# Causal attention: q projected with the head's dimension on the partitions instead of transposed, its weights in one buffer

## The chip, the cores and the metric

The kernel runs on one core of a Trainium2 chip. The metric is the device time of one execution in microseconds (us), the median of several runs. The engines are TensorE (PE in the profile; PEld is its weight load), VectorE (DVE), ScalarE (ACT), GpSimd (POOL) and SyncE (SP), which issues the transfers.

## The reference, cut to what matters

The kernel computes two pre-norm layers on x of 4 x 256 tokens of width 256: a windowed attention, a feed-forward layer with 4-bit weights, a selective scan, and then a block of grouped causal attention followed by experts. The change is in the causal attention alone, with NH = 32 heads, KVH = 4 key/value heads, HD = 128:

```python
h = rmsnorm(x, ln1_w)
q, k, v = rope(heads(h @ Wq, 32)), rope(heads(h @ Wk, 4)), heads(h @ Wv, 4)
# rope: x1, x2 = halves of a head;  [x1*cos - x2*sin, x1*sin + x2*cos]
scores = einsum('bqhd,bkhd->bhqk', q, repeat(k, 8)) / sqrt(128)
attn = softmax(where(causal, scores, -1e9))
o = einsum('bhqk,bkhd->bqhd', attn, repeat(v, 8)).reshape(B, S, 32 * 128) @ Wo
x = x + o
```

Products whose inputs carry full precision are made of three products of rounded parts: each operand is split into a high part (`_h`) and a low part (`_l`, the rest), and `product` (L70) issues low x high, high x low and high x high (L73, L74, L75).

## The kernel before

`causal_attention` (L1507) works group by group (g, a key/value head and its 8 query heads), and in a group batch entry by batch entry (b, 4 of them). A step s is one head of one batch entry: 32 steps to a group, 128 in all. I write r for s modulo 8, and call the 8 steps of one b a block. The order of the work is written out in `schedule` (L1613 on) and each engine runs its own part of that same list, in order; semaphores join them. In step n TensorE computes the scores of step n+1, transposes the probabilities of n-2 (`turn_probs`), multiplies n-3 by the values (`values`) and n-4 by the output weights (`project_out`). Between them come, for the block ahead: k and v projection at r=2 (`kv`), the projection of four q heads m at r=3 and 4 (first four heads, i=0 and 1) and at r=6 and 7 (the other four), the transposes of k at r=5 (`turn_k`) and of q at r=6, 7 and, a block later, r=1, 2 (`turn_q`).

q is projected with tokens on the partitions: call i of `q` takes 128 tokens, a stationary tile of x, and moves four heads' weights (512 columns), 6 matmuls in all, into bank i. VectorE rotates it (`rope`, L1797 on): one product of 512 columns with the cosine (L1802) and two of 256 columns on all partitions with the sine (L1805), GpSimd adds both (L1760) into `qr`. TensorE then transposes two heads a call, four 128x128 transposes (L1929) into one bank, ScalarE copies out q_0 (the first 128 tokens of each head, plain) and q_h (the others, rounded) at L1703 and L1704, and VectorE subtracts to get q_l (L1829). The scores of tokens 0 to 127 are one plain product (L1949), those of 128 to 255 a split one.

In each step VectorE does, in this order: the reciprocal of the sums (L1856), mask and maxima of the next step's scores (`peak`, L1841, L1845), pt_l (L1851, signals p_lo), turn_q or turn_k, ot_l (L1860), once a block z (L1871), and last the rotation. TensorE's `turn_probs` waits for p_lo of the step before. ScalarE does exp (L1720), the copies of the probabilities (L1726, L1727), then q and k, then ot_h (L1731).

The weights of each group are loaded into `early` by SP and split by ScalarE (L1685) and GpSimd (L1744) in 9 pieces at every second step from s=6, kv first, then q, then o, into two alternating buffers for each of wq, wkv, wo. The stage's norm runs in two halves; the second (`norm_rest`: transposes L199, ScalarE's L208 and z L1697, VectorE's L160) stands in `FIRST` behind the two first turn_q.

Of the kernel before, what the change touches and what calls it, by code (L numbers as in the profile page):

```python
# [17 lines left out]
F32 = mybir.dt.float32  # L18
# [59 lines left out]
class Norm:  # L78
# [6 lines left out]
    def __init__(self, core, tag, sb, eps, weight=None, twice=None, rms=False, plain=None, z=None, banks=(0, 1, 2, 3)):  # L85
# [3 lines left out]
        self.own = sem(f"{tag}_stats_written")  # L89
# [12 lines left out]
    def begin(self, dve):  # L102
        self.count = Count(dve, self.own)
        self.scale = self.rs if self.twice is None else self.rs2
# [111 lines left out]
class Core:  # L216


    def __init__(self, nc, ctx):
# [4 lines left out]
        self.norm_vars = self.norms = 0  # L224
        sb = lambda name, shape, dt: ctx.enter_context(nc.sbuf_tensor(name, shape, dt))
# [1262 lines left out]
class AttentionWeights:  # L1488
# [9 lines left out]
    def load(self, sp, g):  # L1498
        wq, wk, wv, wo = self.given
        for to, src in ((self.wkv[:, :, 0:HD1], wk.rearrange("(k p) n -> p k n", p=P)[:, :, ds(g * HD1, HD1)]),  # L1500
                        (self.wkv[:, :, HD1:], wv.rearrange("(k p) n -> p k n", p=P)[:, :, ds(g * HD1, HD1)]),
                        (self.wq, wq.rearrange("(k p) n -> p k n", p=P)[:, :, ds(g * REP1 * HD1, REP1 * HD1)]),
                        (self.wo, wo.rearrange("(h p) n -> p h n", p=P)[:, ds(g * REP1, REP1), :])):
            sp.dma_start(to, src).then_inc(self.loaded, 16)


def causal_attention(core, z, ln1_w, weights_in, consts):  # L1507
# [10 lines left out]
    with scope:  # L1518
# [7 lines left out]
        tables = sb("rope1", [P, 2, 2, 2, HD1], F32)  # L1526
# [3 lines left out]
        qr = sb("qr", [P, 2, QC], F32)  # L1530
# [3 lines left out]
        q_0 = sb("q1_0", [P, 2, QB, P], F32)  # L1534
# [24 lines left out]
        qk_turned = sem("d_qk_turned")  # L1559
        qk_hi = sem("d_qk_high")  # L1560
        qk_lo = sem("d_qk_low")
# [24 lines left out]
        def turn_index(g, m, c):  # L1586
            return 20 * g + 5 * (m // 2) + ((1, 2), (3, 4))[m % 2][c]

        def k_turn_index(g, b):
            return 20 * g + 5 * b  # L1590
# [11 lines left out]
        PIECES = KD * 2 + 1 + REP1 // 2  # L1602

        def weight_piece(n):

            if n == 0:
                return wkv_h, wkv_l, wkv_raw, 0, KD, slice(0, 2 * HD1)
            if n <= 2 * KD:
                half, k = (n - 1) // KD, (n - 1) % KD
                return wq_h, wq_l, wq_raw, k, 1, slice(half * PIECE, (half + 1) * PIECE)  # L1610
            return wo_h, wo_l, wo_raw, 2 * (n - 2 * KD - 1), 2, slice(0, D)

        def schedule(g, first, end, last):  # L1613


            for n in range(first, end):
# [28 lines left out]
                if not last and 6 <= s < 6 + 2 * PIECES and s % 2 == 0:  # L1645
                    yield "weights", gg + 1, (s - 6) // 2

        FIRST = [("kv", 0, 0), ("q", 0, 0, 0), ("q", 0, 0, 1), ("turn_k", 0, 0), ("turn_q", 0, 0, 0),
                 ("turn_q", 0, 0, 1), ("norm_rest",), ("q", 0, 1, 0), ("q", 0, 1, 1), ("scores", 0, 0), ("peak", 0, 0)]
# [14 lines left out]
        with nc.Block() as block:  # L1664
            @block.sync
            def _(sp):
                with nc.allow_non_contiguous_dma(reason="a norm's weights"):
                    sp.dma_start(ln_w[:], ln1_w.rearrange("(k p) -> p k", p=P)).then_inc(loaded_c, 16)
                for n, name in enumerate(("cos1", "sin1")):
                    sp.dma_start(tables[:, 1, n, :, :], consts[name].rearrange("(t p) n -> p t n", p=P))\  # L1670
# [3 lines left out]
                with sp.Fori(1, KVH1) as g:  # L1674
                    sp.wait_ge(w_ready, 4 * g)
                    weights_in.load(sp, g)

            @block.scalar
            def _(act):
                def weights(g, piece):  # L1680

                    hi, _, raw, row, rows, cols = weight_piece(piece)
                    if piece == 0:
                        act.wait_ge(loaded_w, 64 * g + 64)
                    act.activation(hi[:, ds((g & 1) * raw.shape[1] + row, rows), cols], raw[:, row:row + rows, cols],  # L1685
                                   ACT.Copy).then_inc(w_hi, 1)

                for piece in range(PIECES):
                    weights(0, piece)
                act.wait_ge(loaded_c, 16 * 4)  # L1690
# [9 lines left out]
                def turn_q(g, m, c):  # L1700
                    act.wait_ge(qk_turned, turn_index(g, m, c) + 1)
                    bank = psum[:, TURNB, :].rearrange("p (h t n) -> p h t n", h=2, t=2)
                    act.activation(q_0[:, m % 2, 2 * c:2 * c + 2, :], bank[:, :, 0, :], ACT.Copy).then_inc(first_out, 1)  # L1703
                    act.activation(q_h[:, m % 2, 2 * c:2 * c + 2, :], bank[:, :, 1, :], ACT.Copy).then_inc(qk_hi, 1)  # L1704

                def turn_k(g, b):
                    act.wait_ge(qk_turned, k_turn_index(g, b) + 1)
                    act.activation(k_0[:, b % 2, :], psum[:, TURNB, 0:P], ACT.Copy).then_inc(first_out, 1)
                    act.activation(k_h[:, b % 2, :], psum[:, TURNB, 0:S], ACT.Copy).then_inc(qk_hi, 1)
# [23 lines left out]
                run(act, dict(turn_q=turn_q, turn_k=turn_k, kv=kv, softmax=softmax, turn_probs=turn_probs, values=values,  # L1733
# [3 lines left out]
            def _(pool):  # L1737
                def weights(g, piece):

                    hi, lo, raw, row, rows, cols = weight_piece(piece)  # L1740
                    where = ds((g & 1) * raw.shape[1] + row, rows)
                    src = raw[:, row:row + rows, cols]
                    pool.wait_ge(w_hi, PIECES * g + (piece + 1))
                    ins = pool.tensor_tensor(lo[:, where, cols], src, f(hi[:, where, cols]), ALU.subtract)  # L1744
                    if piece in (0, KD, 2 * KD, PIECES - 1):
                        ins.then_inc(w_ready, 1)

                weights(0, 0)
                norm.gpsimd(pool)
                pool.wait_ge(norm.normed, NT * norm.norms_before + TH)  # L1750
                for piece in range(1, PIECES):
                    weights(0, piece)

                def q(g, m, i):
                    pool.wait_ge(parts, q_index(g, m, i) + 1)
                    before = turn_index(g, m - 1, 1) if m else k_turn_index(g, 0) - 1
                    if not known(before, 0):
                        pool.wait_ge(qk_turned, before + 1)
                    slot = q_index(0, m, i) % 2
                    pool.tensor_tensor(qr[:, i, :], part_a[:, slot, :], part_b[:, slot, :], ALU.add).then_inc(roped, 1)  # L1760
# [16 lines left out]
                run(pool, dict(q=q, kv=kv, softmax=softmax, weights=weights))  # L1777

            @block.vector
            def _(dve):  # L1780
# [7 lines left out]
                dve.wait_ge(loaded_c, 16 * 4)  # L1788
                dve.tensor_scalar(tables[:, 0], tables[:, 1], HD1 ** -0.5, None, ALU.mult).then_inc(tables_own, 1)
# [7 lines left out]
                def rope(slot, src, kind, t, heads):  # L1797

                    cos, sin = ((tables[:, kind, n, t:t + 1, :] if t is not None else tables[:, kind, n, :, :])
                                .to_broadcast([P, heads, HD1]) for n in range(2))  # L1800
# [551 lines left out]
```

## Time and profile before

| what | us |
|---|---|
| median of 3 runs | 1177.41 |
| lowest, highest | 1174.01, 1184.52 |
| profiled execution | 1178.93 |
| its span, first to last instruction | 1177.1 |
| mean granted TensorE clock | 0.945 |

The profiled execution takes 1.8 us more than its span. In the rows below, a time line gives start and duration in us, the engine, the line, the operation with output and input names and the number merged; in brackets stands the idle time of the engine before it and what ended it. 1.0 of granted clock is 2.4 GHz, 0.5 is 1.2 GHz.

### The profile page before, as it was taken

The page shows a single profiled execution, that of the slowest core. Times are in us where ns is not written, and L with a number is a line of the kernel's source. Part 1 is how long each engine was busy: PE and PEld are TensorE (multiplying, and loading weights), DVE is VectorE, ACT ScalarE, POOL GpSimd, SP SyncE. Part 2 cuts the span into 40 slices and gives each one's busy share as a digit, 9 for nine tenths or more (in the row PEclk, how much of TensorE's full clock was granted, in tenths as well). Part 3 has the DMA queues.
Part 4 walks back from the last instruction along what each step waited for, and adds up shares of the span by engine and source line. Part 5 has one row for each costly group of instructions (what it writes and reads, how often), then busy time and mean ns, then how long its engine had stood idle before and what let it go on. Part 6 is the DMA issues. An engine that isn't in the chain of part 4 may idle for free. (4 is left out here: it accounts for less than half of the span.)

```text
span 1177.1 us, 22288 instructions
## 1 busy us (share of the span) xinstructions
PE 1065.7 (91%) x6799; PEld 924.7 (79%) x6799; DVE 814.2 (69%) x1988; ACT 632.4 (54%) x1899; POOL 591.4 (50%) x624
## 2 busy tenths in 40 slices
PE   3897888797799659999999999999979999999998
PEld 2676777586455349998999899999978888888887
DVE  7665575625888768788788788888876555555555
ACT  3454553425799636665666567666654333434342
POOL 5243121541777555664565467554534555555553
PEclk9788997798799879999999999999998999999999
DMA  8000000000324020020002000000011111111111
GB/s 248 1 1 1 1 18 1 16 1 25 120 78 147 12 80 2 2 82 2 3 2 82 3 2 2 2 1 1 2 30 34 47 43 50 41 52 40 53 40 50
DMA packets 44099, 41.74 MB, mean 35 GB/s; under 512 B 6161, under 2 KB 40049, under 8 KB 44001
## 3 DMA queue, kind: packets, MB, share of 16 engines
q1 hardware_dynamic: 42384, 39.54, 10.8%
q10 hardware_dynamic: 1616, 0.99, 0.3%
q8 instruction: 50, 0.82, 0.3%
q14 instruction: 49, 0.39, 0.1%
HBM read 39.40 MB, written 1.11 MB: 34 GB/s over the span
## 5 line engine op out<-in xcount | busy, mean ns | idle before, releaser
L2153 POOL TENSOR_TENSOR hid_l<-hid,hid_h 128x512 fp32r<-128x512 f32 x66 | 85.5, 1295 | 134.0 <-ACT hid_h L2122 134.0
L1760 POOL TENSOR_TENSOR qr<-r_part_a,r_part_b 128x512 f32<-128x512 f32 x64 | 82.4, 1287 | 118.0 <-DVE r_part_b L1805 117.9
L1774 POOL TENSOR_TENSOR prob<-prob,rden 128x128 f32<-128x128 f32 (+1 forms) x256 | 123.9, 508 | 22.9 <-DVE rden L1856 22.5
L2180 DVE TENSOR_TENSOR hid<-psum,silu 128x512 f32<-128x512 f32 x66 | 45.6, 691 | 125.1 <-ACT silu L2120 125.0
L1720 ACT ACTIVATE prob<-psum,neg_max 128x128 f32<-128x128 f32 (+1 forms) x256 | 105.3, 418 | 37.0 <-DVE neg_max L1845 30.2
L2172 DVE SCALAR_TENSOR_TENSOR x<-psum,weight,x 128x256 f32<-128x256 f32 x264 | 108.9, 475 | 0.0
L73 PE MATMUL psum<-xt_h,gu_l 128*128 128x512 f32 x264 | 105.9, 401 | 0.6 <-DVE xt_l L160 0.6
L75 PE MATMUL psum<-xt_h,gu_h 128*128 128x512 f32 x264 | 104.7, 397 | 0.0
L74 PE MATMUL psum<-xt_l,gu_h 128*128 128x512 f32 x264 | 104.3, 395 | 0.0
L2120 ACT ACTIVATE silu<-psum 128x512 f32<-128x512 f32 x66 | 39.4, 597 | 115.7 <-PE psum L75 115.7
L1296 POOL TENSOR_TENSOR drive<-u,b_all 128x1024 f32<-128x1024 f32 x32 | 75.5, 2362 | 42.3 <-DVE h L1412 20.8
L1412 DVE TENSOR_TENSOR_SCAN h<-psum,drive 128x512 f32<-128x512 f32 x64 | 76.4, 1214 | 12.3 <-ACT psum L1347 11.9
L73 PE MATMUL psum<-wo_h,ot_l 128*128 (+1 forms) x256 | 83.4, 326 | 0.2 <-DVE ot_l L1860 0.2
L1845 DVE TENSOR_REDUCE neg_max<-psum 128x1 f32<-128x128 f32 (+1 forms) x256 | 79.7, 353 | 4.4
L1726 ACT ACTIVATE pt<-psum 128x128 f32<-128x128 f32 x128 | 35.7, 279 | 87.1 <-PE psum L1959 84.3
L73 PE MATMUL psum<-wd_h,hid_l 128*128 128x256 f32 x264 | 74.7, 283 | 0.6 <-POOL hid_l L2153 0.6
L75 PE MATMUL psum<-wd_h,hid_h 128*128 128x256 f32 x264 | 74.7, 283 | 0.0
L74 PE MATMUL psum<-wd_l,hid_h 128*128 128x256 f32 x264 | 74.6, 283 | 0.0
L1802 DVE TENSOR_TENSOR r_part_a<-psum,rope 128x512 f32<-128x512 f32 (+1 forms) x80 | 50.8, 634 | 34.4 <-PE psum L75 34.2
L1478 PE MATMUL psum<-scaled,ident 128*128 128x512 f32 x128 | 71.7, 643 | 2.3
L74 PE MATMUL psum<-wo_l,ot_h 128*128 (+1 forms) x256 | 72.7, 284 | 0.0
L75 PE MATMUL psum<-wo_h,ot_h 128*128 (+1 forms) x256 | 72.6, 284 | 0.0
(279 smaller groups left out, 3613.7 us busy)
## 6 DMA issues: line engine op xcount, KB each, us to landing
b_all<-scan_b_rows SPq DMA_DIRECT2D x16, 512.0 KB, 3.8
early<-in_L_ffn_Wq_dram SPq DMA_DIRECT2D x4, 1024.0 KB, 5.1
early<-in_L_ffn_Wo_dram SPq DMA_DIRECT2D x4, 1024.0 KB, 7.5
raw<-in_L_ffn_Wg_dram SPq DMA_DIRECT2D x32, 128.0 KB, 2.1
raw<-in_L_ffn_Wu_dram SPq DMA_DIRECT2D x32, 128.0 KB, 2.3
raw<-in_L_ffn_Wd_dram SPq DMA_DIRECT2D x32, 128.0 KB, 2.3
x<-_attn_hidden_states_dram SPq DMA_DIRECT2D x8, 128.0 KB, 4.9
early<-in_L_ffn_w_up_q_dram SPq DMA_DIRECT2D x1, 1024.0 KB, 7.4
```

Of the source, the lines that this page charges most:

```text
L73: pe.matmul(out, ll, rh, start=start, stop=False, skip_group_check=shared)
L74: pe.matmul(out, lh, rl, start=False, stop=False, skip_group_check=shared)
L75: return pe.matmul(out, lh, rh, start=False, stop=stop, skip_group_check=shared)
L1296: pool.tensor_tensor(drive[:, k, :], u[:, k, :], b_all[:, n % BBUF, :], ALU.mult).then_inc(driven, 1)
L1412: dve.tensor_tensor_scan(h[:, k, cols], psum[:, DECAYB + i % 2, :], drive[:, k, cols], 0.0, ALU.mult, ALU.add).then_inc(scanned, 1)
L1478: pe.matmul(psum[:, YB[k] + half, :], core.ident[:], scaled[:, i % 4, :, :], start=n == 0, stop=n == NS - 1, skip_group_check=True).then_i ...
L1720: act.activation(prob[:, s % 4, cols], psum[:, SCOREB[s % 2], cols], ACT.Exp, bias=neg_max[:, s % 2, i:i + 1], accum_out=sums[:, s % 2, i: ...
L1760: pool.tensor_tensor(qr[:, i, :], part_a[:, slot, :], part_b[:, slot, :], ALU.add).then_inc(roped, 1)
L1774: ins = pool.tensor_tensor(at, at, rden[:, s % 4, i:i + 1].to_broadcast([P, (i + 1) * P]), ALU.mult)
L1845: ins = dve.tensor_reduce(neg_max[:, s % 2, i:i + 1], psum[:, SCOREB[s % 2], cols], AX.X, ALU.max, negate=True)
L2153: pool.tensor_tensor(hid_l[:, j, cols], hid[:, c, :], f(hid_h[:, j, cols]), ALU.subtract)\
L2172: dve.scalar_tensor_tensor(core.x[:, t, :], src, scale, core.x[:, t, :], ALU.mult, ALU.add)\
```

## The change

q is projected with the head's dimension (128) on the partitions: the stationary tile is a head's weights, x (256 tokens) moves; call i of `q` makes two heads for all 256 tokens, 12 matmuls of 256 columns. The rotation exchanges the halves of a head, which are now the halves of the partitions: the cosine product keeps 512 columns; each sine product reads 64 partitions, 512 columns, and writes the other 64. The tables for it (`q_tables`) are transposed once by TensorE at the stage's start, from the cosine table and a sine table with its halves exchanged (two more transfers), and scaled by VectorE. `turn_q` is gone; `split_q`, at r=1, 2, 5 and 6, has ScalarE round tokens 128 to 255 from SBUF into q_h and GpSimd subtract to get q_l. The plain q_0 is gone, the scores read `qr`, which is doubled. `wq_h` and `wq_l` hold one group: kv and o pieces are split at steps 6 to 14, q pieces at 21, 23, 25 and 27, the first of each half after the last projection that reads it. SP loads q apart from kv and o. The norms share one semaphore for VectorE's own counts.

```diff
-        wq_h, wq_l = (sb(f"wq_{n}", [P, 2 * KD, REP1 * HD1], F32R) for n in "hl")
+        wq_h, wq_l = (sb(f"wq_{n}", [P, KD, REP1 * HD1], F32R) for n in "hl")
...
+        WHEN = dict(zip((6, 8, 10, 12, 14, 21, 23, 25, 27), KV + O + Q))
...
                 if own and r in (1, 2):
-                    yield "turn_q", gg, 2 * b + 1, r - 1
+                    yield "split_q", gg, 2 * b + 1, r - 1
...
-                if more and r in (6, 7):
-                    yield "turn_q", *ahead(gg, 2 * b + 2), r - 6
+                if more and r in (5, 6):
+                    yield "split_q", *ahead(gg, 2 * b + 2), r - 5
...
             @block.scalar
+                    if kind == "q" and n % KD == 0 and not known(g, 1):
+                        act.wait_ge(projected, q_index(g - 1, 2 * B - 2 + n // KD, 1) + 1)
...
-                    act.activation(q_0[:, m % 2, 2 * c:2 * c + 2, :], bank[:, :, 0, :], ACT.Copy).then_inc(first_out, 1)
-                    act.activation(q_h[:, m % 2, 2 * c:2 * c + 2, :], bank[:, :, 1, :], ACT.Copy).then_inc(qk_hi, 1)
+                def split_q(g, m, i):
+                    act.wait_ge(roped, q_index(g, m, i) + 1)
+                    at = slice(2 * i, 2 * i + 2)
+                    act.activation(q_h[:, m % 2, at, :], qr[:, m % 2, at, P:S], ACT.Copy).then_inc(q_hi, 1)
...
             @block.gpsimd
+                def split_q(g, m, i):
+                    pool.wait_ge(q_hi, q_order(g, m, i) + 1)
+                    at = slice(2 * i, 2 * i + 2)
+                    pool.tensor_tensor(q_l[:, m % 2, at, :], qr[:, m % 2, at, P:S], f(q_h[:, m % 2, at, :]),
+                                       ALU.subtract).then_inc(q_lo, 1)
...
             @block.vector
-                    rope(q_index(0, m, i) % 2, psum[:, PROJB[i], :].rearrange("p (h n) -> p h n", h=QB), 0, i, QB)\
-                        .then_inc(parts, 1)
+                    cos, sin = (q_tables[:, n:n + 1, :].to_broadcast([P, 2, S]) for n in range(2))
+                    dve.tensor_tensor(a, src, cos, ALU.mult)
+                    for c in range(2):
+                        lo, hi = slice(c * HD1 // 2, (c + 1) * HD1 // 2), slice((1 - c) * HD1 // 2, (2 - c) * HD1 // 2)
+                        ins = dve.tensor_tensor(b[lo], src[hi], sin[hi], ALU.mult)
+                    ins.then_inc(parts, 1)
...
             @block.tensor
-                        ins = product(pe, bank, core.xt(k, slice(b * S + i * P, b * S + (i + 1) * P)),
-                                      (wq_h[:, where, cols], wq_l[:, where, cols]), k == 0, k == KD - 1)
+                    for j in range(2):
+                        head = m % 2 * QB + 2 * i + j
+                        for k in range(KD):
+                            cols = slice(head * HD1, (head + 1) * HD1)
+                            ins = product(pe, bank[:, j * S:(j + 1) * S], (wq_h[:, k, cols], wq_l[:, k, cols]),
+                                          core.xt(k, slice(b * S, (b + 1) * S)), k == 0, k == KD - 1)
...
-                def turn_q(g, m, c):
-                    index = turn_index(g, m, c)
-                    pe.wait_ge(roped, q_index(g, m, 1) + 1)
-                    pe.wait_ge(qk_lo, index)
-                    for hh in range(2):
-                        for i in range(2):
-                            head = 2 * c + hh
-                            ins = pe.transpose(psum[:, TURNB, hh * S + i * P:hh * S + (i + 1) * P],
-                                               qr[:, i, head * HD1:(head + 1) * HD1], core.ident[:])
```

## Rows read from the trace of the kernel before

**Rows 1.** The page, part 1: busy us, share of the span, instructions
```profile
PE 1065.7 (91%) x6799; PEld 924.7 (79%) x6799; DVE 814.2 (69%) x1988; ACT 632.4 (54%) x1899; POOL 591.4 (50%) x624
```

**Rows 2.** The windows view, the causal attention's stage: length, busy us of each engine
```profile
420.00:875.00 455.00, 440.08 (x3292) 414.51 (x3292) 363.46 (x1120) 290.17 (x1123) 249.10 (x364) 0.98 0.05 17
```

**Rows 3.** The time line of TensorE
```profile
427.60 0.65 PE L1929 MATMUL psum<-ident,qr 128*128 128x128 f32 x4 [2.57 <-POOL qr L1760]
...
430.02 1.67 PE L199 MATMUL psum<-ident,norm_y 128*128 128x128 f32 x8
...
559.21 0.48 PE L1949 MATMUL psum<-k,q 128*128 128x128 f32 x2 [2.18 <-ACT prob L1720]
...
564.46 0.38 PE L1949 MATMUL psum<-k,q 128*128 128x128 f32 x2
...
591.55 0.38 PE L1949 MATMUL psum<-k,q 128*128 128x128 f32 x2
...
594.73 0.52 PE L1959 MATMUL psum<-ident,prob 128*128 128x128 f32 x3
...
598.80 0.49 PE L1959 MATMUL psum<-ident,prob 128*128 128x128 f32 x3
...
599.69 0.28 PE L74 MATMUL psum<-pt_l,v_h 128*128 128x256 f32 x1
...
600.88 0.39 PE L73 MATMUL psum<-wq_h,xt_l 128*128 x1
...
602.27 0.39 PE L1949 MATMUL psum<-k,q 128*128 128x128 f32 x2
...
602.85 0.49 PE L1959 MATMUL psum<-ident,prob 128*128 128x128 f32 x3
...
603.29 0.28 PE L74 MATMUL psum<-pt_l,v_h 128*128 128x256 f32 x1
...
604.46 0.39 PE L1949 MATMUL psum<-k,q 128*128 128x128 f32 x2
...
605.36 0.52 PE L1959 MATMUL psum<-ident,prob 128*128 128x128 f32 x3 [0.16 <-DVE pt_l L1851]
...
610.08 0.28 PE L73 MATMUL psum<-wkv_h,xt_l 128*128 x1
...
611.51 0.39 PE L1949 MATMUL psum<-k,q 128*128 128x128 f32 x2
...
615.08 0.38 PE L1949 MATMUL psum<-k,q 128*128 128x128 f32 x2
...
618.65 0.38 PE L1949 MATMUL psum<-k,q 128*128 128x128 f32 x2
```

**Rows 4.** The time line of VectorE
```profile
602.47 0.69 DVE L1802 TENSOR_TENSOR r_part_a<-psum,rope 128x512 f32<-128x512 f32 x1 [0.64 <-PE psum L75]
603.08 0.75 DVE L1805 TENSOR_TENSOR r_part_b<-psum,rope 128x256 f32<-128x256 f32 x2
603.74 0.15 DVE L1856 RECIPROCAL rden<-sums 128x2 f32<-128x2 f32 x1
...
605.13 0.41 DVE L1860 TENSOR_TENSOR ot_l<-psum,ot_h 128x256 fp32r<-128x256 f32 x1
...
615.87 0.68 DVE L1802 TENSOR_TENSOR r_part_a<-psum,rope 128x512 f32<-128x512 f32 x1
```

**Rows 5.** Groups of instructions by line and form
```profile
L1829 DVE TENSOR_TENSOR q_l<-psum,q_h 128x256 fp32r<-128x256 f32 x64 | 26.7, 418 | 4.4 <-ACT q_h L1704 3.9
L1703 ACT ACTIVATE q<-psum 128x256 f32<-128x256 f32 x64 | 25.0, 390 | 4.2 <-PE psum L1929 4.2
L665 DVE CAST k_t<-psum 64x512 fp32r<-64x512 f32 x32 | 22.0, 687 | 12.0 <-PE psum L768 11.7
L1767 POOL TENSOR_TENSOR kr<-r_part_a,r_part_b 128x256 f32<-128x256 f32 x16 | 11.8, 738 | 58.0 <-DVE r_part_b L1805 58.0
```

**Rows 6.** The time line of VectorE in the windowed attention
```profile
162.53 1.38 DVE L665 CAST k_t<-psum 64x512 fp32r<-64x512 f32 x2
163.94 0.69 DVE L671 TENSOR_REDUCE neg_max<-psum 128x2 f32<-128x512 f32 x1
```

**Rows 7.** The windows view, columns as above; the last three are PEclk, DMA, GB/s
```profile
560.00:570.00 10.00, 9.99 (x67) 9.44 (x66) 6.85 (x22) 5.74 (x22) 4.12 (x7) 0.83 0.01 3
```

More of the change, by code:

```diff
@@ L88, in __init__ @@
         sem = core.sem
-        self.own = sem(f"{tag}_stats_written")
+        self.own = core.dve_own
         self.var_ready, self.rstd_ready, self.normed, self.turned, self.hi_ready, self.lo_ready = core.norm_sems
@@ L102, in begin @@
     def begin(self, dve):
-        self.count = Count(dve, self.own)
+        self.count = self.c.dve_count
+        self.count.eng = dve
         self.scale = self.rs if self.twice is None else self.rs2
@@ L1601, in causal_attention, with weight_piece, pieces_done @@
         PIECE = 512
[L1602 to L1611, printed above, removed]
+        KV, Q, O = [("kv", 0)], [("q", n) for n in range(2 * KD)], [("o", n) for n in range(REP1 // 2)]
+        PIECES = len(KV + Q + O)
+        WHEN = dict(zip((6, 8, 10, 12, 14, 21, 23, 25, 27), KV + O + Q))
+        def weight_piece(g, kind, n):
+            if kind == "kv":
+                return wkv_h, wkv_l, wkv_raw, (g & 1) * KD, 0, KD, slice(0, 2 * HD1)
+            if kind == "q":
+                return wq_h, wq_l, wq_raw, 0, n % KD, 1, slice(n // KD * PIECE, (n // KD + 1) * PIECE)
+            return wo_h, wo_l, wo_raw, (g & 1) * REP1, 2 * n, 2, slice(0, D)
+        def pieces_done(g, kind, n):
+            order = KV + Q + O if known(g, 1) else KV + O + Q
+            return PIECES * g + (order.index((kind, n)) + 1)
         def schedule(g, first, end, last):
@@ L1644, in schedule @@
                     yield "q", *ahead(gg, 2 * b + 3), r - 6
[L1645 to L1649, printed above, removed]
+                if not last and s in WHEN:
+                    yield "weights", gg + 1, *WHEN[s]
+        FIRST = [("kv", 0, 0), ("q", 0, 0, 0), ("q", 0, 0, 1), ("turn_k", 0, 0), ("split_q", 0, 0, 0),
+                 ("split_q", 0, 0, 1), ("norm_rest",), ("q", 0, 1, 0), ("q", 0, 1, 1), ("scores", 0, 0), ("peak", 0, 0)]
         def run(eng, does):
@@ L1731, in values @@
                     act.activation(ot_h[:, s % 2, :], psum[:, PVB, 0:S], ACT.Copy).then_inc(o_hi, 1)
-                run(act, dict(turn_q=turn_q, turn_k=turn_k, kv=kv, softmax=softmax, turn_probs=turn_probs, values=values,
+                run(act, dict(split_q=split_q, turn_k=turn_k, kv=kv, softmax=softmax, turn_probs=turn_probs, values=values,
                               weights=weights, norm_rest=norm_rest))
@@ L1775, in softmax @@
                     ins.then_inc(p_normed, 1)
-                run(pool, dict(q=q, kv=kv, softmax=softmax, weights=weights))
+                run(pool, dict(q=q, split_q=split_q, kv=kv, softmax=softmax, weights=weights))
             @block.vector
@@ L1872, in project_out @@
                         .then_inc(z_added, 1)
-                run(dve, dict(q=q, kv=kv, turn_q=turn_q, turn_k=turn_k, peak=peak, turn_probs=turn_probs,
+                run(dve, dict(q=q, kv=kv, turn_k=turn_k, peak=peak, turn_probs=turn_probs,
                               softmax=softmax, values=values, project_out=project_out, norm_rest=norm_rest))
@@ L1878, in _ @@
             def _(pe):
+                pe.wait_ge(loaded_c, 16 * 6)
+                for n, table in enumerate((tables[:, 0], swapped)):
+                    for t in range(2):
+                        ins = pe.transpose(psum[:, TURNB, n * S + t * P:n * S + (t + 1) * P], table[:, t, :], core.ident[:])
+                ins.then_inc(tables_turned, 1)
                 norm.tensor(pe, (0,))
@@ L1948, in scores @@
                     first, second = bank[:, 0:P], bank[:, P:BANDS]
-                    pe.matmul(first, q_0[:, m % 2, h % QB, :], k_0[:, b % 2, :], start=True, stop=True,
+                    pe.matmul(first, qr[:, m % 2, h % QB, 0:P], k_0[:, b % 2, :], start=True, stop=True,
                               skip_group_check=True)
@@ L1989, in norm_rest @@
                     norm.tensor(pe, (1,))
-                run(pe, dict(q=q, kv=kv, turn_q=turn_q, turn_k=turn_k, scores=scores, turn_probs=turn_probs,
+                run(pe, dict(q=q, kv=kv, turn_k=turn_k, scores=scores, turn_probs=turn_probs,
                              values=values, project_out=project_out, norm_rest=norm_rest))
```

160 lines of the change are left out of this document (81 added, 79 removed).

## The prediction

> **What bounds the kernel now.** I read the page first [rows 1]: TensorE is busy 91% of the span, no other engine over 70%. The change touches one stage only, causal attention, so next come the windows of that stage [rows 2]: from 420 to 875 us TensorE is busy 440 of 455 us, VectorE 363, ScalarE 290, GpSimd 249. That looks like a stage which pays for every TensorE instruction and for nothing else. The time lines correct this picture. The stage runs in steps, one head each; eight steps make a block (one batch entry), and r is the step's number in its block. In TensorE's time line [rows 3] the step at 602.27 (r=0: no projection, no transposes of q) takes 604.46-602.27 = 2.19 us, and its transposes of the probabilities (L1959) start 0.58 after the step. The blocks repeat: r=5 starts at 591.55 and again at 618.65, 27.10 us apart. And TensorE stands still at two places in each block: at r=1 L1959 comes 605.36-604.46 = 0.90 us after the step's start instead of 0.58, and at r=6 it comes 594.73-591.55 = 3.18 us after the start of r=5, where 2.19 + 0.22 for the transposes of k + 0.58 = 2.99 would do: stalls of 0.32 and 0.19 us. Both are the first transposes after a short step that follows a projection of q; the code makes them wait for p_lo, which VectorE signals with pt_l of the step before. VectorE's line [rows 4] shows why it is late: it can start the rotation of q only when TensorE has projected it (602.47), spends 603.74-602.47 = 1.27 us on it (L1802, L1805), and only then does reciprocal, mask, two maxima and pt_l, so that L1959 starts 605.36-603.74 = 1.62 us after the rotation's end. So there are two bounds: TensorE's own work, and behind each projection a chain through VectorE that is nearly as long.
>
> **TensorE, part by part.** Each turn_q (64 in all: 4 groups, 8 m, 2) goes with its four transposes. From the start of the probabilities' transposes to the second matmul (L74) of `values` it is 599.69-598.80 = 0.89 us with them and 603.29-602.85 = 0.44 without [rows 3]: 0.45 us each, 28.8 us in all. A projection of q keeps its columns but comes as 12 matmuls of 256 instead of 6 of 512. Six of 512 took 602.27-600.88 = 1.39; twelve of 256 (the k and v projection) took 611.51-610.08 = 1.43 [rows 3]. I charge 0.04 more, 2.6 us over 64. TensorE alone would gain 26.2 us, 1.63 us a block.
>
> **VectorE, part by part.** The subtraction q_l goes (0.418 us busy, about 0.33 of VectorE's pace) [rows 5]; it lay in steps r=1, 2, 6, 7 and moves to GpSimd. The rotation grows. The product with cosine stays 512 columns, 0.61 us from start to start [rows 4]. The two sine products are now each 512 columns on 64 partitions instead of 256 on 128. The price is per column and not per partition: a 64-partition copy of 512 columns took 687 ns, as the full ones do [rows 5, 6]. Without anything else the rotation is 0.61+0.60+0.66 = 1.87 us. But the nearest rows show one thing more. Two 64-partition copies of 512 columns, one on each half of the partitions, take 163.94-162.53 = 1.41 us from the first's start to that of the instruction behind them [rows 6], where two at 0.61 would take 1.22: changing the partition half costs about 0.1 us each time, as the overlap with the predecessor goes. In the new rotation three starts change half: the first sine product (it reads the upper half), the second, and the reciprocal behind. That gives 0.70+0.70+0.72 = 2.12 us. Bounds: 1.87 (no such cost with two inputs) and 2.27 (each change 0.15). I take 2.12, by rows 6.
>
> The Trainium skill says the same in a general form (VectorE: DVE Perf Modes, section "Two Vector instructions with no wait between them"): an instruction whose input or output starts in another quadrant of partitions than the last one in that memory waits until all earlier ones have finished. The trace agrees with its 0.1 us for one input; by that rule all three starts are held and the rotation is 2.12, without it 1.87.
>
> **Other engines.** ScalarE loses the copy q_0 (0.390 each, 64) [rows 5]; it is no bound and I count nothing. GpSimd gains 64 subtractions of 256 columns, by kr's row 0.738 us each, 47 us on 249 of 455 [rows 2, 5]; at about 65% it stays the second idlest engine. In the order written out, a pair of heads is split at the earliest one step after GpSimd has summed it and two steps before the scores read it, so I count nothing. Where weight pieces now fall into r=5 and r=7, one block a group, that margin thins: at worst one subtraction late at two places, 1.5 us a group, 4 in all. The weights of q in one buffer: their raw pieces come at steps 21 to 27 of a group, the first use is step 27 and the third piece step 30, so nobody waits; the transfers of the next group start when the last piece is split, 11 steps before the next use, over 30 us by the step's length. 0. The table of q is transposed while VectorE still computes statistics; the new transfers land in that time as well. 0.
>
> **The chain, worked out over one block.** New values, time 0 at the start of r=4; a step is 2.19, plus 1.43 with q or kv, plus 0.22 with turn_k (two transposes, half of 0.45). Behind a rotation's end the next L1959 starts at the earliest 1.62 later, and VectorE is free for the next rotation 1.72 later (603.74 to ot_l at 605.13, and its 0.33) [rows 4].
> - The rotation of r=3 starts at 0.74 (before: 615.87 against 615.08 [rows 3, 4]; the z addition and ScalarE's late exp precede it) and ends at 2.86. L1959 of r=5 could start at 3.62+0.58 = 4.20, must wait until 4.48: stall 0.28.
> - VectorE starts r=4's rotation at 4.58, ends at 6.70. TensorE starts r=6 at 4.48+1.61+0.22 = 6.31, L1959 would be 6.89, is 8.32: stall 1.43.
> - r=7 starts at 8.32+1.61+1.43 = 11.36, r=0 at 14.98. A rotation starts 0.20 behind its projection (602.47 against 602.27) or when VectorE is free: they run 11.56 to 13.68 and 15.40 to 17.52. L1959 of r=1 would be 17.75, is 19.14: stall 1.39.
> - r=2 at 20.75, r=3 at 24.37, r=4 again at 27.99.
> So 28.0 us a block against 27.10 now: the stalls grow from 0.5 to 3.1 us, which is more than the 1.63 that TensorE saves. The same recurrence with the old values gives 26.9, so the difference is 0.9 to 1.1; I take 0.95. There are 15 such blocks: +14 us. At the stage's start the two turn_q held up the second half of the norm (TensorE came to L199 only at 430.02, the first of them at 427.60 after a wait of 2.57 us [rows 3]); that can now come about 4 us sooner, of which longer rotations and ScalarE's z take back half: -2. The granted clock: in the stretch around the idle of 2.18 us at 559.2 TensorE was granted 0.83, part of the time at 1.2 GHz [rows 3, 7]; I add 1 us for a new stall that falls badly. Sum 14 - 2 + 1 = +13: 1178.9 + 13 = 1191.9 on the profiled execution (span 1177.1 and 1.8 around it), which is 1.5 above the median of the runs; on the median that is 1190.4, and I say 1190.5. The rivals below are on the median too.
>
> **Rivals.**
> - *VectorE's chain costs nothing, TensorE sets the time* (the other side, faster): -26.2 and -2, so 1149. For it: 97% busy in the stage. Against it: the two stalls already there, and the sum over a block. It decides if a 512-column product on 64 partitions takes the time of 256 columns; rows 5 and 6 say no. With a rotation of 1.27 the block would be 25.3.
> - *The two effects cancel*: with a rotation of 1.87 the same recurrence gives 27.0 a block, nothing in all, and -2 at the start: 1175. For it: the row on half changes is of copies, with one input.
> - *The stalls also take the clock*: 30 stalls of 1.4 us. After the 2.18 us stall, step and q took 564.46-559.21 = 5.25 us instead of 3.58, +1.7 [rows 3]. If half of the 30 did this, +25: 1215. Against it: 1.4 is well under 2.18, and the steady stage shows no stall between 0.3 and 2.18 that could tell. The Trainium skill (TensorE: Matmul & The Clock Gate, "Part 1: The HAM clock gate") has the gate follow how busy the engine was lately; how the trace bears on stalls of 1.4 us is open, so it stays a rival.
> - *GpSimd becomes late* in weight steps: 4 us in all, inside the forecast's own range.
>
> **How the numbers follow.** Forecast 0.45, cancel 0.25, TensorE alone 0.12, clock 0.18. The forecast's own range is 1184 to 1200 (rotation 2.05 to 2.27; 0.1 us of rotation moves a block by 0.39, the whole by 6). The range 1160 to 1210 leaves out most of the fast rival and the worst of the clock. A measurement here tells apart about 1%, 11.8 us: slower than 1189.2 holds 0.29 of the forecast's 0.45 and the clock's 0.18, in all 0.47; faster than 1165.6 holds the fast rival and 0.01, 0.13; the rest 0.40.
>
> **What would show it.** In the profile of the changed kernel: no L1929 transposes, a q projection of 1.43; sine products 64x512 with about 0.69 us each and starts 0.70 apart (1.87 or 2.12 decides between forecast and cancelling); stalls of 1.4 us before L1959 at r=6 and r=1, put down to DVE pt_l; blocks of 28.0 us; TensorE busy under 92% of the stage with VectorE near 86%. Wrong: blocks near 25.5, or stalls that name GpSimd's q_l, or a granted clock well under 0.94.

## The result and the profile after

The changed kernel takes 1194.35 us (median of 4 runs, 1190.3 to 1196.03), the kernel before in the same comparison 1176.88. The ratio is 1.0117, 95% interval 1.0081 to 1.0153: slower by a little over 1%. The profiled execution has a span of 1191.8 us against 1177.1.

The page's first part answers to [rows 1], the window of the stage, here given its own 468 us, to [rows 2]. Columns are as there: share of the span and instructions; length, busy time of PE, PEld, DVE, ACT, POOL, then granted clock, DMA share, GB/s.

```profile
PE 1043.6 (88%) x6931; PEld 916.3 (77%) x6931; DVE 838.2 (70%) x1924; ACT 620.0 (52%) x1835; POOL 634.5 (53%) x688
...
420.00:888.00 468.00, 417.17 (x3410) 405.34 (x3408) 388.46 (x1054) 277.30 (x1059) 291.44 (x426) 0.98 0.05 16
```

TensorE is busy 23 us less in a stage window that is 13 us longer: the saving is there and is not on the path. VectorE gained 25 us and stands at 83% of the stage. The time line of TensorE in the changed kernel (answers to [rows 3]; L1968 starts a step, L1978 are the transposes of the probabilities, L73 the first product behind):

```profile
592.56 0.39 PE L1968 MATMUL psum<-k,qr 128*128 128x128 f32 x2
...
593.40 0.52 PE L1978 MATMUL psum<-ident,prob 128*128 128x128 f32 x3
...
595.25 0.39 PE L1968 MATMUL psum<-k,qr 128*128 128x128 f32 x2
...
597.24 0.52 PE L1978 MATMUL psum<-ident,prob 128*128 128x128 f32 x3 [1.25 <-DVE pt_l L1872]
597.90 0.36 PE L73 MATMUL psum<-pt_h,v_l 128*128 128x256 f32 x1
...
600.70 0.39 PE L1968 MATMUL psum<-k,qr 128*128 128x128 f32 x2
...
602.89 0.28 PE L73 MATMUL psum<-xt_h,wq_l 128*128 128x256 f32 x1
...
604.33 0.39 PE L1968 MATMUL psum<-k,qr 128*128 128x128 f32 x2
...
606.53 0.38 PE L1968 MATMUL psum<-k,qr 128*128 128x128 f32 x2
...
608.50 0.52 PE L1978 MATMUL psum<-ident,prob 128*128 128x128 f32 x3 [1.24 <-DVE pt_l L1872]
608.83 0.36 PE L73 MATMUL psum<-pt_h,v_l 128*128 128x256 f32 x1
...
617.46 0.39 PE L1968 MATMUL psum<-k,qr 128*128 128x128 f32 x2
...
621.10 0.39 PE L1968 MATMUL psum<-k,qr 128*128 128x128 f32 x2
```

Read it from step to step. From 606.53 (r=1) L1978 comes 1.97 us later instead of 0.58: a stall of 1.39. From 595.25 (r=6) it comes 1.99 later: 1.41. From 592.56 (r=5), 0.84: a stall of 0.26. Over the 15 blocks the stall at r=1 stays at 1.38 to 1.48; that at r=6 lies between 1.03 and 1.41, mostly at 1.2 to 1.3; that at r=5 comes in three blocks and is absent in the twelve others. The projection takes 604.33-602.89 = 1.44, and r=5 starts again at 621.10, 28.54 us after 592.56 (617.46 is r=4). All block times below are such distances between the starts of r=5. And the time line of VectorE (answers to [rows 4]):

```profile
596.68 0.41 DVE L1872 TENSOR_TENSOR pt_l<-psum,pt_h 128x256 fp32r<-128x256 f32 x1
597.01 0.41 DVE L1855 TENSOR_TENSOR k_l<-psum,k_h 128x256 fp32r<-128x256 f32 x1
597.35 0.41 DVE L1881 TENSOR_TENSOR ot_l<-psum,ot_h 128x256 fp32r<-128x256 f32 x1
...
600.90 0.69 DVE L1832 TENSOR_TENSOR r_part_a<-psum,rope_q 128x512 f32<-128x512 f32 x1 [1.30 <-PE psum L75]
601.60 1.39 DVE L1835 TENSOR_TENSOR r_part_b<-psum,rope_q 64x512 f32<-64x512 f32 x2
603.02 0.17 DVE L1877 RECIPROCAL rden<-sums 128x2 f32<-128x2 f32 x1
...
604.75 0.68 DVE L1832 TENSOR_TENSOR r_part_a<-psum,rope_q 128x512 f32<-128x512 f32 x1
...
606.87 0.17 DVE L1877 RECIPROCAL rden<-sums 128x2 f32<-128x2 f32 x1
...
617.76 0.68 DVE L1832 TENSOR_TENSOR r_part_a<-psum,rope_q 128x512 f32<-128x512 f32 x1
```

The rotation takes 603.02-600.90 = 2.12 us, with 0.70 between the first two starts. From 606.87, its end, to L1978 at 608.50 are 1.63 us. The waits between 560 and 860 us name VectorE's chain on both sides: ScalarE's exp waits for the maxima, TensorE's transposes wait for pt_l, twice a block (us in total, times, longest):

```profile
ACT prob L1742 <- DVE neg_max L1866: 58.8, 49, 1.7
...
PE psum L1978 <- DVE pt_l L1872: 24.4, 21, 1.3
```

Where did the 14.7 us of span come from? The stage's beginning (the first statistics of its norm at 399.77 us against 402.76) is 3.0 us earlier, in stages that the change leaves alone. From there to the start of r=3 of the first block (the L1968 behind the k and v projection, 440.98 against 445.25) it is 41.2 us against 42.5 (-1.3). The 15 blocks behind it, up to r=3 of the last block (869.84 against 857.34), take 428.9 against 412.1 us (+16.8, 1.12 a block; most blocks 28.1 to 28.5 against 27.1, and the two with a long idle at a group's end, [rows 3] at 559.2, 31.7 and 32.0 against 31.1 and 30.7). The last block's end is +0.2, and the experts' stage, again unchanged, +2.0. So the change itself is worth +15.7; what is left is how one execution differs from another.

### The profile page after: what moved, and what is told of

Its sections match the earlier page's. It is cut to its first block and busy times, and to the rows that moved or that the text cites. A ratio compares the mean times of both kernels' runs of the same rounds, so it can differ in the third digit from the quotient of the medians.

```text
span 1191.8 us, 22425 instructions
## 1 busy us (share of the span) xinstructions
PE 1043.6 (88%) x6931; PEld 916.3 (77%) x6931; DVE 838.2 (70%) x1924; ACT 620.0 (52%) x1835; POOL 634.5 (53%) x688
## 3 DMA queue, kind: packets, MB, share of 16 engines
HBM read 39.53 MB, written 1.11 MB: 34 GB/s over the span
## 5 line engine op out<-in xcount | busy, mean ns | idle before, releaser
L73 PE MATMUL psum<-xt_h,gu_l 128*128 128x512 f32 x264 | 106.5, 404 | 0.3 <-DVE xt_l L161 0.3
L74 PE MATMUL psum<-xt_l,gu_h 128*128 128x512 f32 x264 | 104.7, 397 | 0.0
L1299 POOL TENSOR_TENSOR drive<-u,b_all 128x1024 f32<-128x1024 f32 x32 | 75.5, 2360 | 42.5 <-DVE h L1415 20.8
L1978 PE MATMUL psum<-ident,prob 128*128 128x128 f32 x384 | 64.4, 277 | 35.5 <-DVE pt_l L1872 35.1
L1835 DVE TENSOR_TENSOR r_part_b<-psum,rope_q 64x512 f32<-64x512 f32 x128 | 88.1, 688 | 1.7
L73 PE MATMUL psum<-wo_h,ot_l 128*128 (+1 forms) x256 | 83.3, 325 | 0.2 <-DVE ot_l L1881 0.2
L73 PE MATMUL psum<-xt_h,wq_l 128*128 128x256 f32 x256 | 73.7, 288 | 3.6 <-DVE r_part_b L1850 3.2
L1978 PEld LDWEIGHTS psum<-ident,prob 128*128 128x128 f32 x384 | 44.3, 141 | 41.5 <-issue 41.2
L73 PE MATMUL psum<-wd_h,hid_l 128*128 128x256 f32 x264 | 74.7, 283 | 0.6 <-POOL hid_l L2172 0.6
L74 PE MATMUL psum<-wd_l,hid_h 128*128 128x256 f32 x264 | 74.6, 282 | 0.0
```

Source lines behind the costliest of these rows:

```text
L73: pe.matmul(out, ll, rh, start=start, stop=False, skip_group_check=shared)
L74: pe.matmul(out, lh, rl, start=False, stop=False, skip_group_check=shared)
L1835: ins = dve.tensor_tensor(b[lo], src[hi], sin[hi], ALU.mult)
L1978: ins = pe.transpose(psum[:, PTURNB, i * P:(i + 1) * P], prob[:, s % 4, i * P:(i + 1) * P], core.ident[:])
```

## The experiments

The theory is that of the prediction: TensorE's saving is real; the longer rotation on VectorE delays pt_l, and TensorE's transposes behind it, by more. Of the rivals, GpSimd's new work and the weights' new places remained to be tested, and whether changing the partition half costs anything.

**Full-width sine products (e1_cols256).** All else as changed; the exchange of a head's halves is left out, so that a sine product has 256 columns on 128 partitions again.

```diff
-                        ins = dve.tensor_tensor(b[lo], src[hi], sin[hi], ALU.mult)
+                        ins = dve.tensor_tensor(b[:, c, :], src[:, c, :], sin[:, c, :], ALU.mult)
```

> The changed kernel, but each sine product of the rotation covers 128 partitions and 256 columns (one head) instead of 64 partitions and 512 columns; the exchange of the halves is left out. Theory (TensorE's saving is real, the longer rotation on VectorE eats it through pt_l): rotation 1.27 us again, stalls at r=6 and r=1 back to about 0.3, blocks of 25.3 to 25.6 us instead of 28.3, so 1152 us. Rival (the loss is elsewhere: GpSimd's new subtraction, the late q weights, twelve matmuls for six): no more than 5 us come back, 1189.

Measured: 1153.51 us, ratio to the kernel before 0.9789 (0.9742 to 0.9836). Blocks of 25.95 us, 0.35 more than the upper end of what I expected; a wait that this kernel has too and that e4 below isolates accounts for most of that (at r=6 L73 starts 0.66 us after L1978, not 0.33). This is what the change would have brought had the rotation kept its length: the other edits together are worth -2.1%, and the rotation alone turns that into +1.2%. GpSimd's q_l, the late weights and the twelve matmuls were all in this kernel, so they are not what costs.

**One partition half (e2_one_half).** The sine products keep 512 columns on 64 partitions but both use partitions 0 to 63; the upper half of the product is left out, and `r_part_b` is cleared once at the stage's start (one instruction, 0.91 us).

```diff
-                    for c in range(2):
-                        lo, hi = slice(c * HD1 // 2, (c + 1) * HD1 // 2), slice((1 - c) * HD1 // 2, (2 - c) * HD1 // 2)
-                        ins = dve.tensor_tensor(b[lo], src[hi], sin[hi], ALU.mult)
+                    for to in (b, spare[:, slot, :].rearrange("p (h n) -> p h n", h=2)):
+                        ins = dve.tensor_tensor(to[0:P // 2], src[0:P // 2], sin[0:P // 2], ALU.mult)
```

> The changed kernel, but both sine products read and write partitions 0 to 63 (the second into a spare tile), still 512 columns each; the upper half of the product is left out. So VectorE does the same number of columns without ever changing the partition half. Theory: the starts follow at 0.61 instead of 0.70 us, rotation 1.88 instead of 2.11, blocks shorter by about 0.95, 1180 us. Rival (the half change costs nothing, the instruction is just that long): 1194.

Measured: 1179.46 us, ratio 0.9999 (0.997 to 1.0029), blocks of 27.0 or 27.65. Its VectorE time line holds a whole rotation:

```profile
607.44 0.69 DVE L1834 TENSOR_TENSOR r_part_a<-psum,rope_q 128x512 f32<-128x512 f32 x1
608.04 0.67 DVE L1836 TENSOR_TENSOR r_part_b<-psum,rope_q 64x512 f32<-64x512 f32 x1
608.64 0.67 DVE L1836 TENSOR_TENSOR spare<-psum,rope_q 64x512 f32<-64x512 f32 x1
609.24 0.15 DVE L1878 RECIPROCAL rden<-sums 128x2 f32<-128x2 f32 x1
```

The three starts are 0.60 apart and the rotation is 609.24-607.44 = 1.80 us (a little under the 1.88 expected). The same columns, without the change of half, are 0.32 us shorter, and the kernel is 1.2% faster: 0.32 in each of 64 rotations became some 14 us (the 15 blocks take 413.1 us where the changed kernel's take 428.9). A long rotation alone is no loss against the kernel before; the change of half makes it one. The expectation of the rival, that nothing changes against the changed kernel, falls. Whether the change of half in what is read or in what is written costs the time, this run does not separate. It is also the "two effects cancel" case of the prediction, as a kernel.

**k_l behind ot_l (e4_k_behind).** A new step of the chain, found in the lines above: at r=6 L73 at 597.90 starts 0.66 us after L1978; at r=1, where VectorE has no k_l, it is 0.33 (608.50 to 608.83). It follows the end of ot_l (597.35 + 0.41 = 597.76), and ot_l stands behind k_l. (The 0.74 of the expectation below is 0.66 in the trace.)

```diff
+                if more and r == 5:
+                    yield "low_k", *ahead_b(gg, b + 1)
...
-                run(dve, dict(q=q, kv=kv, turn_k=turn_k, peak=peak, turn_probs=turn_probs,
+                run(dve, dict(q=q, kv=kv, low_k=turn_k, peak=peak, turn_probs=turn_probs,
```

> The changed kernel, with VectorE's subtraction k_l at r=5 moved behind ot_l. In the profile of the changed kernel the values of r=6 start 0.74 us after L1978 and not 0.32, right behind the end of ot_l, which stands behind k_l. Theory: 0.34 us a block come back, 16 blocks, 5 us: 1189. Rival (that gap is something else, or the time is lost again at r=7): 1194.

Measured: 1191.81 us, ratio 1.0099 (1.0068 to 1.0131). TensorE's time line at r=6:

```profile
596.53 0.52 PE L1980 MATMUL psum<-ident,prob 128*128 128x128 f32 x3 [1.23 <-DVE pt_l L1874]
596.86 0.36 PE L73 MATMUL psum<-pt_h,v_l 128*128 128x256 f32 x1
```

L73 now follows after 0.33, in every block, and the blocks fell by 0.33 (27.8 and 28.2 where 28.1 and 28.5 stood), as expected. But 2.5 us of whole time lie inside the interval of the two ratios: the size is shown by the blocks, not by the medians.

**A longer rotation in the kernel before (e5_before_long).** One more 512-column product in each rotation, its result unused.

```diff
+                        if heads == QB and c == 0:
+                            dve.tensor_tensor(spare[:, slot, :].rearrange("p (h n) -> p h n", h=heads), src, cos, ALU.mult)
```

> The kernel before, with one more 512-column product in every rotation of q (result unused), nothing else. Rotation 1.88 instead of 1.27 us, TensorE's work as before. Theory (recurrence of the prediction with the old TensorE values): stalls of 1.2 us at r=6 and 0.9 at r=1, blocks 28.7 instead of 26.9 to 27.1, +27 us: 1204. Rival A (VectorE has 90 us of idle time in the stage, it hides 39 us): 1177. Rival B (every us on VectorE counts): 1216.

Measured: 1202.13 us, ratio 1.0186 (1.0133 to 1.0239), blocks of 28.3 to 28.8; the rotation there is 1.87 us long. The stall at r=1 is 0.91, as expected; that at r=6 lies between 0.8 and 1.15 where 1.2 was said. So 0.61 us on VectorE, 64 times, cost about 22 us (1.0186 of 1177), neither nothing nor the full 39, and 5 under the recurrence's 27. VectorE's idle time of [rows 2] hid less than half of it; that fits the theory, in which that idle time lies in front of the projections and not in front of pt_l.

**q_l back on VectorE (e7_ql_dve).**

```diff
-                run(pool, dict(q=q, split_q=split_q, kv=kv, softmax=softmax, weights=weights))
+                run(pool, dict(q=q, kv=kv, softmax=softmax, weights=weights))
...
-                run(dve, dict(q=q, kv=kv, turn_k=turn_k, peak=peak, turn_probs=turn_probs,
+                run(dve, dict(q=q, split_q=split_q, kv=kv, turn_k=turn_k, peak=peak, turn_probs=turn_probs,
```

> The changed kernel with the subtraction q_l back on VectorE, behind pt_l at r=1, 2, 5 and 6. Theory (VectorE's chain decides): only the one at r=5 stands in front of an ot_l that TensorE waits for, 0.33 us a block, 5 us: 1199. Rival (moving q_l to GpSimd is what costs): faster than the changed kernel, 1185 or less.

Measured: 1233.6 us, ratio 1.0452 (1.0408 to 1.0496). The direction was right, the size missed by 35 us. VectorE's time line at one of the stalls:

```profile
611.63 0.41 DVE L1855 TENSOR_TENSOR k_l<-psum,k_h 128x256 fp32r<-128x256 f32 x1
611.96 1.10 DVE L1850 TENSOR_TENSOR q_l<-qr,q_h 128x256 fp32r<-128x256 f32 x1
612.99 0.41 DVE L1881 TENSOR_TENSOR ot_l<-psum,ot_h 128x256 fp32r<-128x256 f32 x1
...
614.70 0.42 DVE L1850 TENSOR_TENSOR q_l<-qr,q_h 128x256 fp32r<-128x256 f32 x1
```

GpSimd's in the same microseconds:

```profile
611.50 1.28 POOL L1766 TENSOR_TENSOR wo_l<-early,wo_h 128x512 f32 x1
```

TensorE's:

```profile
611.86 0.52 PE L1978 MATMUL psum<-ident,prob 128*128 128x128 f32 x3 [1.25 <-DVE pt_l L1872]
613.54 0.45 PE L73 MATMUL psum<-pt_h,v_l 128*128 128x256 f32 x1 [1.16 <-DVE ot_l L1881]
613.80 0.42 PE L74 MATMUL psum<-pt_l,v_h 128*128 128x256 f32 x1
...
617.87 0.39 PE L1968 MATMUL psum<-k,qr 128*128 128x128 f32 x2
```

And TensorE's windows of 10 us on either side (length, PE busy, granted clock, DMA share, GB/s):

```profile
600.00:610.00 10.00, 9.90 (x86) 1.00 0.00 0
610.00:620.00 10.00, 7.59 (x51) 0.83 0.01 2
```

Two things were not in my account. q_l on VectorE reads two SBUF tiles, and where GpSimd is at work when it starts, it takes longer: here 1.10 us instead of 0.42 (GpSimd's instruction ends at 612.78, q_l at 613.06), 0.8 at this place in most blocks. ot_l is late by as much. And TensorE now stands still twice, 1.25 and 1.16 us with 0.5 of work between, and behind that its clock is down, from 1.00 to a mean of 0.83, so part of the time at 1.2 instead of 2.4 GHz (L74 takes 0.42 us; at the higher clock, in the changed kernel, 0.28): from 613.54 to the end of the step it takes 4.33 us for work that takes 2.80 (597.90 to 600.70) in the changed kernel. That is the clock rival of the prediction. It did not come in the changed kernel, whose stalls of 1.4 us stand alone; it came here in most blocks (30.75 to 31.4 us), and the mean clock of the execution is 0.927 where the changed kernel has 0.95. No run separates the longer stall from the clock, but the blocks allow an estimate. In two of the 15 the granted clock stayed at 1.00 through r=6; there that step takes 5.79 us against 5.06 in the changed kernel, 0.73 more. In most others it takes 7.52 against 5.27, 2.25 more. So the clock makes about 1.5 us in each of 13 blocks, some 20 of the 37 us by which the 15 blocks grew; the rest is q_l on VectorE, at r=6 and again at r=2 (3.9 to 4.1 against 3.63).

**Only the weights' part (e8_before_one_buffer).** The kernel before with one buffer for q's weights, the new order of pieces and steps, and q loaded apart.

```diff
-        wq_h, wq_l = (sb(f"wq_{n}", [P, 2 * KD, REP1 * HD1], F32R) for n in "hl")
+        wq_h, wq_l = (sb(f"wq_{n}", [P, KD, REP1 * HD1], F32R) for n in "hl")
...
+        WHEN = dict(zip((6, 8, 10, 12, 14, 21, 23, 25, 27), KV + O + Q))
```

> The kernel before with only the weights' part of the change: one buffer for q's weights, pieces in the new order and steps, q loaded apart. Theory: no effect, 1177. Rival (ScalarE's and GpSimd's pieces at r=5 and r=7 hurt): 4 us more, 1181.

Measured: 1177.76 us, ratio 0.9976 (0.995 to 1.0001). No effect that can be told from none; certainly no loss of 4 us.

**The rotation one step later (e3_late).** If the rotation's place is what costs, the order can be mended. VectorE and GpSimd take each rotation after the small instructions of the next step.

```diff
+                if more and r in (4, 5):
+                    yield "rotate", *ahead(gg, 2 * b + 2), r - 4
+                if more and r == 7:
+                    yield "rotate", *ahead(gg, 2 * b + 3), 0
+                if own and r == 0 and n >= REP1:
+                    yield "rotate", gg, 2 * b + 1, 1
```

> The changed kernel with the same work, but VectorE and GpSimd take each rotation of q one step later, behind the small instructions of the next step (r=4, 5, 7 and 0 instead of the ends of 3, 4, 6 and 7). By the recurrence: the rotation of r=4's q now runs in front of step 6's maxima, and L1978 that waits for it is that of r=7, behind a long step, so the stall at r=6 goes (1.4 and the 0.34 behind k_l); that of r=7's q moves from r=1 to r=2 and stays 1.4, as steps 0 and 1 are both short. Blocks 26.5 instead of 28.3, 1168 us. Rival (VectorE is nearly full, order does not matter): 1190.

Measured: 1197.39 us, ratio 1.0147 (1.01 to 1.0194). My expectation missed by 29 us. The recurrence knew only TensorE and VectorE. ScalarE's time line at r=6:

```profile
575.66 0.42 ACT L1732 ACTIVATE q_h<-qr 128x256 fp32r<-128x256 f32 x1 [2.52 <-POOL qr L1783]
575.98 0.37 ACT L1759 ACTIVATE ot_h<-psum 128x256 fp32r<-128x256 f32 x1
```

The split at r=6 needs the sum of a rotation that now comes at the end of r=5. ScalarE waits for it 2.52 us, with ot_h behind in its queue, and everything that needs ot_h waits too: r=7 takes TensorE 4.55 us instead of 3.63.

**The same with that split moved (e9_late_split).**

```diff
-                if more and r in (5, 6):
-                    yield "split_q", *ahead(gg, 2 * b + 2), r - 5
+                if more and r in (5, 7):
+                    yield "split_q", *ahead(gg, 2 * b + 2), (r - 5) // 2
```

> The late rotation again, with one difference: ScalarE's and GpSimd's split of the block's second pair of heads moves from r=6 to r=7. In the late rotation's time line ScalarE stood 2.52 us in front of that q_h, waiting for GpSimd's sum, with ot_h of the step queued behind it; r=7 took 4.55 us instead of 3.62. Theory (the missed 29 us came mostly from this wait): r=6 and r=7 lose 0.8 to 1.2 us less, blocks about 27.2, 1180 us. Rival (the late rotation is bad whatever the split's place): 1197.

Measured: 1183.93 us, ratio 1.0043 (1.0016 to 1.007). 13 us of the 29 come back (12 by the ratios), as the wait would have it; 1180 was expected. This kernel's trace says where the rest lies. Of a block of 27.38 us, r=2 takes 5.28 instead of 3.63, which the expectation of e3 had (L1984 stands 1.40 us for pt_l). But r=6 takes 3.96 (its values still start 0.33 late, behind k_l and a wait of VectorE for ot_h), r=7 3.85, r=1 2.39, where 3.63, 3.63 and 2.19 would do: 0.75 a block, 11 us, that the recurrence did not hold.

**Every rotation in front of a long step (e6_spread).** The last rotation of a block goes to the end of r=1, the splits to r=1, 3, 5, 7, k_l behind ot_l.

```diff
-                if own and r in (1, 2):
-                    yield "split_q", gg, 2 * b + 1, r - 1
+                if own and r in (1, 3):
+                    yield "split_q", gg, 2 * b + 1, r // 2
...
+                if more and r in (4, 5):
+                    yield "rotate", *ahead(gg, 2 * b + 2), r - 4
+                if more and r == 7:
+                    yield "rotate", *ahead(gg, 2 * b + 3), 0
+                if own and r == 1 and n >= REP1:
+                    yield "rotate", gg, 2 * b + 1, 1
```

> As the late rotation, but the last one of a block goes to the end of r=1 (in front of step 2, which is long), the splits of q to r=1, 3, 5 and 7, and k_l behind ot_l. By the recurrence no rotation stands in front of a short step's pt_l, TensorE's work (24.9 us a block) and VectorE's (24.2) nearly fill a block of 25.3 to 26: 1152 us. Rival (with both engines over 93% their small waits add up): 1168 as the late rotation alone.

Measured: 1165.05 us, ratio 0.987 (0.9828 to 0.9913): faster than both kernels, but 13 us above what I expected and close to the rival's 1168. Against e9 the step r=2 falls from 5.28 to 3.63, for the last rotation's new place, and r=3 and r=7 grow by 0.2 and 0.3. Blocks of 26.25 us are 1.3 above the 24.9 that TensorE needs (8 steps of 2.19, 5 projections of 1.44, 0.22 for k's transposes). The first of the waits that are left, in TensorE's time line:

```profile
569.55 0.39 PE L1976 MATMUL psum<-k,qr 128*128 128x128 f32 x2
...
570.59 0.52 PE L1986 MATMUL psum<-ident,prob 128*128 128x128 f32 x3 [0.30 <-DVE pt_l L1880]
```

L1986 comes 1.04 after the step's start at r=7 instead of 0.58. VectorE's time line shows why:

```profile
566.18 0.42 DVE L1889 TENSOR_TENSOR ot_l<-psum,ot_h 128x256 fp32r<-128x256 f32 x1 [0.61 <-ACT ot_h L1761]
566.52 0.68 DVE L1840 TENSOR_TENSOR r_part_a<-psum,rope_q 128x512 f32<-128x512 f32 x1
...
568.63 0.42 DVE L1863 TENSOR_TENSOR k_l<-psum,k_h 128x256 fp32r<-128x256 f32 x1
```

The rotation taken at r=5 starts late, as ot_l in front of it waits 0.61 us for ScalarE; with k_l behind it, VectorE's small instructions of the next step start only at 568.98.

## Why the prediction was right, and where it was off

- *Two bounds in the stage, TensorE's work and the chain through the rotation*: shown. With a short rotation the changed kernel gains 2.1% (e1), with a longer one the kernel before loses 1.9% (e5).
- *TensorE -26.2 us*: its busy time fell by 23 in the stage, a projection takes 1.44 (1.43 said). With the stalls taken off, the steps of a block add up to 25.0 us where they were 27.10-0.32-0.19 = 26.6: the 1.63 a block that was forecast.
- *Rotation 1.27 to 2.12*: 2.12. The two parts of it, columns and changes of half, were taken apart by e2: 1.80 against 2.12 is worth 1.2%. The rule of the Trainium skill (VectorE: DVE Perf Modes, "Two Vector instructions with no wait between them") holds for the two-input products too: the start behind the full-width product is 0.70 later, not 0.61, just behind that product's end (600.90+0.69 = 601.59). The upper bound of 2.27 was added up wrongly (1.87 and three times 0.15 are 2.32); nothing hangs on it.
- *Stalls at r=6 and r=1 of 1.43 and 1.39*: at r=1 1.39. At r=6 1.41 in the block shown, 1.2 to 1.3 in most.
- *Stall at r=5 of 0.28*: 0.26 in three blocks, nothing in twelve. This term was wrong for most blocks; the lines below show why.
- *A term was missing*: TensorE's values at r=6 wait for ot_l as well, which stands behind k_l; 0.33 a block (e4's blocks).
- *The sum of a block*: 1.12 us more than before where 0.95 was said, 16.8 us instead of 14. That it came so close is in part luck, see below.
- *Start of the stage -2*: -1.3. *Clock +1*: nothing; the granted clock of the stage is 0.98 as before.
- *GpSimd and the weights, 0*: e1 and e8 bear it out for the kernel as changed.
- *The forecast of 1190.5 against 1194.35* is thus 2.8 of the blocks' term and the way executions differ. VectorE came to 83% of the stage where 86 was said. The cancelling rival was wrong by the half changes, TensorE alone by the columns, the clock rival by this: single stalls of 1.4 us left the clock up.

The chain began with a rotation 0.74 us into r=4, read off one block of the kernel before. In that block ScalarE splits a piece of the weights in front of its exp at r=2, and VectorE's reciprocal, and with it z and the rotation, wait for the exp. From the kernel before:

```profile
612.04 0.63 ACT L1685 ACTIVATE wo_h<-early 128x512 f32 x1
...
613.50 0.17 DVE L1856 RECIPROCAL rden<-sums 128x2 f32<-128x2 f32 x1 [0.30 <-ACT prob L1720]
```

In the changed kernel only three blocks have a piece there, the three with a stall at r=5. One of them, and the same reciprocal in the block behind it, without a piece:

```profile
585.82 0.63 ACT L1708 ACTIVATE wo_h<-early 128x512 f32 x1
...
587.29 0.17 DVE L1877 RECIPROCAL rden<-sums 128x2 f32<-128x2 f32 x1 [0.31 <-ACT prob L1742]
...
588.93 0.39 PE L1968 MATMUL psum<-k,qr 128*128 128x128 f32 x2
...
589.66 0.68 DVE L1832 TENSOR_TENSOR r_part_a<-psum,rope_q 128x512 f32<-128x512 f32 x1
...
615.45 0.15 DVE L1877 RECIPROCAL rden<-sums 128x2 f32<-128x2 f32 x1
```

With the piece the rotation starts 589.66-588.93 = 0.73 us into r=4, as the prediction had it; without, 617.76-617.46 = 0.30 (0.20 to 0.39 in the blocks without one, apart from the two at a group's end). Put 0.30 into the prediction's recurrence and a block comes to 27.55, with no stall at r=5 and 1.27 at r=6; most blocks took 28.1. The 0.55 between are the 0.33 for ot_l and some small terms: behind a stall L73 comes 0.33 after L1978 instead of 0.25, twice a block, and the steps without a stall add up to 0.08 more. So a term of 0.44 that most blocks do not have stood in for 0.55 that was missing, and 28.0 was said where 28.1 came. The mechanism is shown by the experiments; the closeness of that sum is luck. e1, in which the rotation's start at r=4 delays nothing, shows the missing terms bare: 25.95 against the prediction's 25.3.

## What to carry to other kernels

An engine with idle time is not free: ask where its work stands in its queue, and what the bounding engine needs from the instruction behind. Here 0.32 us per rotation from changes of partition half were worth 1.2% of the kernel, on an engine that was idle a sixth of the stage. Work whose result is needed late belongs in front of a step in which the bounding engine has much to do; and when it is moved, every in-order queue that waits for its result must move with it, or the wait only changes its engine. And a delay that is read off one repetition belongs to that one until a second has been looked at: the 0.74 us above came with a piece of weights that most blocks do not have.

## What the runs showed that I had not expected

VectorE's subtraction of two SBUF tiles (q_l in e7_ql_dve) took 0.42 us when GpSimd stood still or was about to end, and 0.56 to 1.28 us when it began while GpSimd was inside an instruction that reads SBUF; it then ended about 0.3 us after that one. Over the whole execution (minimum, median and maximum in ns):

```profile
L1850 DVE TENSOR_TENSOR q_l<-qr,q_h x64: 415/417/1277, 427.1 to 909.2; 128x256 fp32r<-128x256 f32 x64
```

Most stay at the median; the longest of the steady blocks (0.79 to 1.11) lie at r=5, in front of the ot_l that TensorE waits for. Products with an operand in PSUM (k_l and pt_l at 0.41, the rotation at 0.69 and 0.67) kept their times beside the same GpSimd work. The Trainium skill has this as a rule (SBUF — State Buffer, "Who interferes with whom"): a VectorE instruction with two SBUF inputs contends with a GpSimd instruction that reads SBUF. The trace agrees, with 0.42 against 0.56 to 1.28. In the kernel before q_l read one operand from PSUM and took 0.418 [rows 5]; in the new layout both lie in SBUF. So the move of q_l to GpSimd, which I had priced at nothing, is part of the change's worth: with it undone the kernel takes 1233.6 against 1194.35, 3.3% more.

TensorE's granted clock came down beside some of the stalls and not beside others. Single stalls of 1.4 us in every block left the stage at 0.98. In e7, stalls of 1.25 and 1.16 us with 0.5 between stand in a window of 10 us at 0.83; part of the time was at 1.2 GHz in 13 of the 15 blocks, and in two, with stalls of 1.04 and 1.13, r=6 ran at 1.00 throughout. The idle of 2.18 us of the kernel before stands beside 0.83 as well [rows 3, 7].
